# A selective scan on eight cores: dt*u made by GpSimd in fp32 and expanded by row-tiled fp32 matmuls

## Chip, cores and metric

One Trainium2 chip, all 8 cores, each with one image of the batch of 8. The metric is device microseconds of the slowest core. The engines are TensorE (PE), VectorE (DVE), ScalarE (ACT), GpSimd (POOL) and SyncE (SP, which issues the DMAs).

## What is computed

Two layers follow each other on an image of 64x64x192. Layer 0 is a state-space block with an MLP. Layer 1 splits the channels: the left 96 go through two 3x3 convolutions and a 1x1, the right 96 through a selective scan with 192 inner channels, 16 states and 4 directions over the 4096 pixels. The change touches the scan alone:

```python
delta = jax.nn.softplus(jnp.einsum('bkrl,kdr->bkdl', dts, dt_proj_w) + dt_proj_b[None, :, :, None])
A = -jnp.exp(A_logs)
def step(h, t):
    u_t, d_t, b_t, c_t = t
    h = jnp.exp(d_t[..., None] * A) * h + (d_t * u_t)[..., None] * b_t[:, :, None, :]
    return (h, jnp.einsum('bkdn,bkn->bkd', h, c_t))
```

`d_t * u_t` is the product that this change makes elsewhere. Here `u` is the image after a depthwise convolution and silu, in row order (directions 0 and 2) and in column order (1 and 3).

## The kernel before

Each core has phases a (layer 0's projection and convolution), b (its scan in chunks), c (gate and MLP), e (layer 1's input projection and depthwise convolution), f (dt and the drive dt*u), s (the scan), d (the left half), g and h (norm, gate, output). One list of steps, made by `order()` (L188), is walked by every engine: an engine carries out its part of each step in this order, and semaphores join them. So an instruction's place in its engine's queue is set by hand. In the list the streams of steps are laid beside the scan's slots: `streams` (L218) puts the f steps beside units 0 to 160, and the left half beside units 176 to 310. An f step pair `p` (0 to 15) makes two (direction, channel half, quarter of the pixels) blocks `u` of 96x1024 each, 32 blocks in all.

For one block in f: TensorE multiplies by dt's weights (`f_steps`), ScalarE takes relu, abs, exp and ln, GpSimd adds the two halves of the softplus in `f_soft` (L1886) into R0, which SP stores as `dld`. VectorE's `f_drive` (L1710, the instructions themselves at L1502) multiplies R0 by the image C1, which lies in tile RB (for directions 1 and 3 in C1T, the same tile read down its columns), into E0, and subtracts E0's upper 16 bits, giving E1. TensorE's `f_rest` (L942) subtracts E1's upper 16 bits with an identity and a minus-identity matmul. ScalarE's `f_rest` (L1342) copies the three bf16 parts into PP, and SP stores them as `ptd`. The three parts together are dt*u.

The scan has 384 units. A unit is 16 channels x 8 states = 128 partitions x 1024 pixels; four units share 32 channels (two channel groups, two state halves). For unit `u`:
- SP fetches dt, repeated over 8 partitions (`fetch_de`, ring of 3, one for two units), and the three parts of dt*u for 32 channels (`fetch_pt` L2137: three DMAs, one for four units, ring of 2).
- ScalarE makes the decay exp(dt*A) (`s_decay` L1359), 128x1024.
- TensorE expands dt*u from 32 channels to 128 partitions with the 0/1 matrix SELB: two bf16 matmuls of 512 columns with 96 rows used (the sum over rows adds the three parts) into PSUM tile PU (`s_expand` L953). PU has two buffers, so the expansion of unit u waits for the scan of u-2.
- VectorE multiplies PU by B (`s_input`, L1502) and runs the scan (L1750), which writes H, a ring of 4.
- GpSimd multiplies H by C (L1894) into HC, a ring of 3, and TensorE sums over states with 4 x 2 column-tiled fp32 matmul records into PY; ScalarE copies PY out after each fourth unit.

From unit 160 on, each fourth unit (`by_pool`, L77) is different: its expansion goes to two banks PB in two steps (`s_expand_to_bank` L962), ScalarE copies them to H, GpSimd multiplies by B (L1900), and VectorE only scans. Its decay lies in PU, so the expansion of the unit after it waits until the scan before it is done.

SP's issues stand in the same order: `s_slot` (L2195) issues fetches of later units, stores and the fetches for the left half between the f stores. Before the first scan SP fetches B and C, then `fetch_pt` for each of the ring, then three dt tiles.

Of the kernel before, what the change touches and what calls it, by code (L numbers as in the profile page):

```python
# [84 lines left out]
ND, NA, NH, NHC, NBR, NPT = 3, 2, 4, 3, 2, 2  # L85
# [3 lines left out]
NR, NL, NE, NE1, NX = 5, 4, 3, 4, 4  # L89
# [7 lines left out]
def parts(name, i):  # L97


    if name in ("a.load", "a.side", "b.fetch", "b.store", "c.load", "g.load", "h.load", "h.rest"):  # L100
# [12 lines left out]
        "f.steps": [TURN] * 4, "f.soft": [TURN] * 4, "f.drive": [TURN] * 4, "f.rest": [TURN] * 6,  # L113
# [74 lines left out]
def order():  # L188
# [24 lines left out]
    soon, half = drive.index(("f.rest", 2, 5)) + 1, drive.index(("f.rest", 7, 5)) + 1  # L213

    follow = [[(name, 1, q) for q in range(4)] for name in ("f.steps", "f.soft")]
    chain[0][14:14], chain[0][10:10] = follow[1], follow[0]
# [18 lines left out]
def emptied(name, i, p):  # L235
# [44 lines left out]
    if name == "f.rest" and p % 3 < 2:  # L280
        return [("f_x2", 2 * (2 * i + p // 3) + p % 3 + 1)]
# [7 lines left out]
def released(name, i, p):  # L289

    if name in ("d.conv1", "d.conv2", "d.conv3"):
        return name, i, 1 if name == "d.conv3" else 9
    if name == "f.rest" or name == "s":
        return name, i, 1 if name == "s" else p + 1
    if name in ("g.mean", "g.var"):
        return name, i, 2
    if name == "h.base":
        return "h.final", i, p + 1
    return name, i, p
# [24 lines left out]
           "f_wd f_xp f_xd f_dt f_st f_ex f_ln f_sp f_p f_x1 f_p1 f_d2 f_x2 "  # L324
# [94 lines left out]
def upper(t):  # L419

    return t.bitcast(BF)[..., 1::2]


# [13 lines left out]
class Tiles:  # L437


    def __init__(self, nc, A, ctx):  # L440
# [24 lines left out]
        self.ptd = dram("ptd", (4, 3, 192, L), BF)  # L465
# [8 lines left out]
        self.SELB = sb("SELB", [128, 512], BF)  # L474
        self.NEGB = sb("NEGB", [128, 128], BF)
        self.MINUS = sb("MINUS", [96, 96], BF)
# [8 lines left out]
        self.SEL = self.SELB[:, :].rearrange("p (g c) -> p g c", g=4)  # L485
# [7 lines left out]
        self.PTS = sb("PTS", [128, NPT * 512])  # L493
        self.PT = self.PTS[:, :].bitcast(BF).rearrange("p (n t) -> p n t", n=NPT)
# [16 lines left out]
        def both():  # L511
# [125 lines left out]
def strip(i):  # L637
# [10 lines left out]
    "f": [("f_dt", 64), ("f_xp", 16), ("f_sp", 32), ("f_p1", 32), ("f_x2", 64)],  # L648
# [8 lines left out]
    "f": [f"xd{j}" for j in range(NX)] + [f"pp{j}" for j in range(3)] + [f"dl{j}" for j in range(NDL)],  # L657
# [9 lines left out]
def tensor_steps(K, X):  # L667
# [371 lines left out]
    def h_final(i, p):  # L1039
# [8 lines left out]
        if p % 2:  # L1048
# [6 lines left out]
          "f.project": f_project, "f.steps": f_steps, "f.rest": f_rest, "s": s_slot, "g.mean": g_mean, "g.var": g_var,  # L1055
# [15 lines left out]
def scalar_steps(K, X):  # L1071
# [357 lines left out]
    def h_final(i, p):  # L1429
# [4 lines left out]
        if i >= 2:  # L1434
# [9 lines left out]
          "f.steps": f_steps, "f.soft": f_soft, "f.rest": f_rest, "s": s_slot, "g.mean": g_mean,  # L1444
# [4 lines left out]
def vector_setup(K):  # L1449
# [48 lines left out]
def vector_steps(K, X):  # L1498
# [892 lines left out]
```

## Time and profile before

| | us |
|---|---|
| median of 3 runs | 2570.28 |
| lowest, highest | 2560.8, 2592.07 |
| the profiled execution | 2596.68 |
| its span, first to last instruction, slowest core (core 4) | 2594.7 |
| spans of the eight cores | 2532.7 to 2594.7 |
| first scan, last scan start | 1061.6, 2540.7 |

The profile is of one execution and shows its slowest core. Times in it count from the span's start. An engine's busy time leaves out waits and DMA issues. Matmuls are pipelined, so the time from one matmul's start to the next one's says more than the duration of a record. An fp32 matmul is two records. All helpers' instructions carry the helper's line (L678 for matmuls, L1075 for ScalarE, L1502 for VectorE's two-input operations), so the tile names tell the steps apart: PU<-PTS,SELB is the expansion, PY<-SC,CB the reduction, PB<-RA,PX a convolution of the left half, PU<-PU,BRS the multiply by B.

### The profile page before, as it was taken

How to read it: one execution, taken by the hardware profiler on the slowest of the kernel's cores; microseconds unless marked ns; L12 is line 12 of the kernel's file. 1: busy time of each engine (PE TensorE's matmuls, PEld its weight loads, DVE VectorE, ACT ScalarE, POOL GpSimd, SP SyncE). 2: the span in 40 equal slices, each digit the busy share in tenths (PEclk: the TensorE clock that was granted, in tenths of full speed). 3: DMA queues.
4: the chain of work that ended last, by engine and by line, in shares of the span. 5: the costliest groups of instructions: out<-in, count | busy, mean ns of one | idle time of the engine just before them, and what ended most of it. 6: DMA issues, size and time to landing. Idle time of an engine off the chain costs nothing. (4 is left out here: it accounts for less than half of the span.)

```text
span 2594.7 us, 29468 instructions; the slowest of 8 cores (2532.7 to 2594.7 us)
## 1 busy us (share of the span) xinstructions
PE 1950.0 (75%) x9586; PEld 876.0 (34%) x9586; DVE 1834.9 (71%) x1539; ACT 1249.4 (48%) x2215; POOL 1417.6 (55%) x739
## 2 busy tenths in 40 slices
PE   7993989877899979567666665565678878756768
PEld 3552777763333323122111111111222222213315
DVE  3572444443222436599999999999999998998993
ACT  3552434331234456676665655654555554553542
POOL 1122555442101001367676777768898887877771
PEclk9885888787789989788887777676899898887775
DMA  3334222224213112646555555466645667567352
GB/s 87 117 115 70 89 95 86 86 83 154 91 49 107 33 43 86 187 131 177 139 151 156 141 152 148 122 178 159 154 129 144 151 161 176 137 162 178 93 141 71
DMA packets 174829, 319.94 MB, mean 123 GB/s; under 512 B 34220, under 2 KB 91800, under 8 KB 174680
## 3 DMA queue, kind: packets, MB, share of 16 engines
q1 hardware_dynamic: 174680, 318.07, 45.9%
q8 instruction: 79, 1.29, 0.2%
q14 instruction: 70, 0.57, 0.1%
HBM read 226.31 MB, written 91.68 MB: 123 GB/s over the span
## 5 line engine op out<-in xcount | busy, mean ns | idle before, releaser
L1894 POOL TENSOR_TENSOR SC<-SC,BRS 128x1024 f32<-128x1024 f32 x384 | 955.3, 2495 | 336.1 <-DVE SC L1750 240.4
L1750 DVE TENSOR_TENSOR_SCAN SC<-SC,CR,PU 128x1024 f32<-128x1024 f32 x244 | 572.6, 2347 | 46.5 <-ACT SC L1075 14.0
L678 PE MATMUL PU<-PTS,SELB 128*128 128x512 bf16 x656 | 244.5, 462 | 462.5 <-DVE SC L1750 442.9
L1075 ACT ACTIVATE SC<-SC,A 128x1024 f32<-128x1024 f32 x328 | 374.0, 1141 | 124.6 <-DMA SC<-dld 122.4
L1502 DVE TENSOR_TENSOR PU<-PU,BRS 128x1024 f32<-128x1024 f32 x328 | 397.1, 1211 | 24.0 <-PE PU L678 23.6
L678 PE MATMUL PY<-SC,CB 128*32 128x256 f32 x3072 | 292.6, 463 | 0.1
L678 PEld LDWEIGHTS PU<-PTS,SELB 128*128 128x128 bf16 x656 | 50.9, 102 | 679.5 <-issue 673.3
L678 PE MATMUL PU<-RA,RB 128*128 128x64 f32 (+3 forms) x774 | 248.4, 477 | 27.2 <-DVE RA L1502 26.5
L1750 DVE TENSOR_TENSOR_SCAN SC<-SC,PU 128x1024 f32<-128x1024 f32 x84 | 192.1, 2287 | 24.0 <-ACT SC L1075 13.3
L1839 POOL TENSOR_TENSOR RB<-RA,RB 128x768 f32<-128x768 f32 x64 | 116.2, 1816 | 161.2 <-issue 113.2
L678 PEld LDWEIGHTS PU<-RA,RB 128*128 128x128 f32 (+2 forms) x774 | 134.1, 222 | 124.6 <-issue 95.7
L678 PE MATMUL PB<-RA,PX 96*128 96x512 f32 x288 | 169.1, 677 | 0.6 <-ACT SC L1075 0.6
L678 PEld LDWEIGHTS PY<-SC,CB 128*32 128x32 f32 x3072 | 71.5, 120 | 227.6 <-issue 182.8
L1900 POOL TENSOR_TENSOR SC<-SC,BRS 128x1024 f32<-128x1024 f32 x56 | 132.0, 2357 | 11.6 <-ACT SC L1075 11.2
L1861 POOL TENSOR_TENSOR RA<-RA 128x1536 f32<-128x1536 f32 x8 | 27.4, 3420 | 201.3 <-DMA RA<-y0d 201.3
L1075 ACT ACTIVATE RA<-PB 32x128 f32<-32x128 f32 (+4 forms) x197 | 86.2, 438 | 87.6 <-PE PB L678 40.4
L1505 DVE SCALAR_TENSOR_TENSOR T<-RA,V,T 128x512 f32<-128x512 f32 x96 | 80.9, 843 | 64.2 <-POOL T L1800 61.6
L678 PE MATMUL PB<-RA,RB 128*128 128x64 f32 (+2 forms) x478 | 119.7, 403 | 1.9 <-issue 1.9
L1075 ACT ACTIVATE SC<-PB 128x512 f32<-128x512 f32 x112 | 61.8, 595 | 104.9 <-PE PB L678 80.9
L1075 ACT ACTIVATE RA<-PU 128x384 f32<-128x384 f32 (+2 forms) x194 | 74.7, 385 | 70.1 <-DVE PU L1502 46.3
L1800 POOL TENSOR_TENSOR T<-T,PX 128x512 f32<-128x512 f32 x24 | 31.7, 1321 | 137.7 <-ACT PX L1075 137.6
L1075 ACT ACTIVATE PU<-SC,A 128x1024 f32<-128x1024 f32 x56 | 62.5, 1116 | 88.9 <-DVE SC L1750 88.9
(285 smaller groups left out, 3275.3 us busy)
## 6 DMA issues: line engine op xcount, KB each, us to landing
SC<-dld SPq DMA_DIRECT2D x192, 512.0 KB
BRS<-bcd SPq DMA_DIRECT2D x64, 512.0 KB, 8.5
PTS<-ptd SPq DMA_DIRECT2D x288, 64.0 KB, 4.2
ptd<-RA SPq DMA_DIRECT2D x22, 576.0 KB, 4.0
y0d<-RA SPq DMA_DIRECT2D x64, 192.0 KB, 6.8
RA<-y0d SPq DMA_DIRECT2D x16, 768.0 KB, 6.3
yd<-YS SPq DMA_DIRECT2D x96, 128.0 KB, 3.8
tkd<-RB SPq DMA_DIRECT2D x32, 262.0 KB, 2.6
```

What stands on the lines that cost most here:

```text
L678: return nc.tensor.matmul(out, w, x, start=start, stop=stop, skip_group_check=True)
L1075: return ac.activation(out, in_, f, **kw)
L1502: return v.tensor_tensor(out, a, b, op)
L1505: return v.scalar_tensor_tensor(out, a, s, b, op0, op1)
L1750: v.tensor_tensor_scan(h, a, x, 0.0 if first else K.CR[:, gi:gi + 1], MUL, ADD).then_inc(S["s_scan"], 1)
L1800: po.tensor_tensor(o, o, o8, ADD).then_inc(S["side"], 1)
L1839: po.tensor_tensor(K.MM[u % 2].rearrange("p (h t) -> p h t", h=6), K.EE[u % 2].rearrange("p (h t) -> p h t", h=6), K.GS[u % 2].unsqueeze(1 ...
L1861: po.tensor_tensor(K.Y0, K.Y0, K.Y1, ADD).then_inc(S["c_ysum"], 1)
L1894: po.tensor_tensor(K.HC[:, w % NHC, :], K.H[:, w % NH, :], K.BR[:, (w // 24) % NBR, 1, w % 2, :], MUL).then_inc(S["s_mulC"], 1)
L1900: po.tensor_tensor(K.H[:, w % NH, :], K.H[:, w % NH, :], K.BR[:, (w // 24) % NBR, 0, w % 2, :], MUL).then_inc(S["po_mul"], 1)
```

## The change

The product is made by GpSimd, after its add for the same block, in fp32. It is stored to DRAM in fp32 as it is (`dtud`), the split into bf16 parts with its VectorE, TensorE and ScalarE instructions is gone, and E0 has five buffers. `fetch_pt` becomes one DMA for four units: 32 channels x 1024 pixels are laid as two halves of 512 pixels on two sets of 32 partitions; four slots are laid on 128 partitions by two column strips, and the fetch is issued four units earlier. The expansion of a half is an fp32 matmul with 32 rows, the two halves of a unit in different row tiles. The 0/1 matrix is repeated for all four row tiles.

```diff
-ND, NA, NH, NHC, NBR, NPT = 3, 2, 4, 3, 2, 2
+ND, NA, NH, NHC, NBR, NPT = 3, 2, 4, 3, 2, 4
-NR, NL, NE, NE1, NX = 5, 4, 3, 4, 4
+NR, NL, NE, NX = 5, 4, 5, 4
-        "f.steps": [TURN] * 4, "f.soft": [TURN] * 4, "f.drive": [TURN] * 4, "f.rest": [TURN] * 6,
+        "f.steps": [TURN] * 4, "f.soft": [TURN] * 4, "f.drive": [TURN] * 2, "f.rest": [TURN] * 2,
...
-        self.SELB = sb("SELB", [128, 512], BF)
+        SEL = sb("SEL", [128, 512])
-        self.PTS = sb("PTS", [128, NPT * 512])
-        self.PT = self.PTS[:, :].bitcast(BF).rearrange("p (n t) -> p n t", n=NPT)
+        self.PTS = sb("PTS", [128, NPT * 256])
...
+    def channels(self, u, q):
+
+        v = u // 4
+        rows, cols = slice(64 * (v % 2) + 32 * q, 64 * (v % 2) + 32 * q + 32), strip(v // 2 % (NPT // 2))
+        return self.SEL[rows, u % 4, :], self.PTS[rows, cols]
...
     def s_expand(u):
         v = u // 4
-        pe.wait_ge(S[f"pt{v % 2}"], 48 * (v // 2 + 1))
+        pe.wait_ge(S[f"pt{v % NPT}"], 16 * (v // NPT + 1))
         if u >= 2:
             pe.wait_ge(S["s_scan"], u - 1)
         for q in range(2):
-            t = mm(K.PU[:, u % 2, strip(q)], K.SEL[:, u % 4, :], K.PT[:, v % NPT, strip(q)], True, True)
+            sel, x = K.channels(u, q)
+            t = mm(K.PU[:, u % 2, strip(q)], sel, x, True, True)
         t.then_inc(S["s_PU"], 1)
...
+    def f_drive(p, part):
+        kk, v_ = p // 8, p % 8
+        q4, m = divmod(v_, 2)
+        u = 2 * p + part
+        r, e = K.R0[u % NR], K.E0[u % NE]
+        po.wait_ge(*X.at("f_sp", u + 1))
+        if u >= NE:
+            po.wait_ge(*X.at(f"pp{u % NE}", 16 * (u // NE)))
+        if kk == 0:
+            po.tensor_tensor(e, r, K.C1[:, m, q4 * 1024:(q4 + 1) * 1024], MUL).then_inc(S["f_p"], 1)
+        else:
+            po.tensor_tensor(e.rearrange("p (w h) -> p w h", h=64), r.rearrange("p (w h) -> p w h", h=64),
+                             K.C1T[:, m, q4 * 16:(q4 + 1) * 16, :], MUL).then_inc(S["f_p"], 1)
...
     def f_rest(p, part):
-        if part % 3 < 2:
-            return
-        u = 2 * p + part // 3
+        u = 2 * p + part
         k, rows, cols = place(u)
-        sp.wait_ge(*X.at("f_x2", 2 * u + 2))
-        sp.wait_ge(*X.at("f_p1", u + 1))
-        dma(K.ptd[k, :, rows, cols].rearrange("a c t -> c a t"), K.PP[u % 3], f"pp{u % 3}")
+        sp.wait_ge(*X.at("f_p", u + 1))
+        dma(K.dtud[k, cols.start // 1024, rows, :], K.E0[u % NE], f"pp{u % NE}")
...
-        for a in range(3):
-            dma(K.PT[32 * a:32 * a + 32, n % NPT, :],
-                K.ptd[k, a, 32 * d:32 * d + 32, c * 1024:(c + 1) * 1024], f"pt{n % 2}")
+        dma(K.PTS[64 * (n % 2):64 * (n % 2) + 64, strip(n // 2 % (NPT // 2))],
+            K.dtud[k, c, 32 * d:32 * d + 32, :].rearrange("r (q n) -> q r n", q=2), f"pt{n % NPT}")
...
-            for n in range(NPT):
+            for n in range(3):
                 fetch_pt(n)
...
-            if u % 4 == 2 and NPT <= (u + 6) // 4 < NU // 4:
-                fetch_pt((u + 6) // 4)
+            if u == 6:
+                fetch_pt(3)
+            if u % 4 == 2 and 4 <= (u + 10) // 4 < NU // 4:
+                fetch_pt((u + 10) // 4)
```

`s_expand_to_bank` changes in the same way as `s_expand`. VectorE's `f_drive` and the `f_rest` of TensorE and ScalarE are removed.

## Rows read from the trace of the kernel before

**Rows 1.** The page, its first part: busy us (share of the span) and instructions of each engine
```profile
PE 1950.0 (75%) x9586; PEld 876.0 (34%) x9586; DVE 1834.9 (71%) x1539; ACT 1249.4 (48%) x2215; POOL 1417.6 (55%) x739
```

**Rows 2.** Busy time by stretch: length, then each engine's busy us (instructions), granted clock, DMA
```profile
1062.00:1749.00 687.00, 448.33 (x1969) 127.89 (x1967) 648.53 (x377) 425.52 (x687) 486.69 (x188) 0.79 0.56 150
1806.00:2270.00 464.00, 359.31 (x1821) 118.89 (x1820) 439.87 (x246) 236.39 (x415) 407.20 (x175) 0.88 0.62 151
2270.00:2541.00 271.00, 177.95 (x1076) 74.70 (x1074) 254.07 (x153) 128.22 (x222) 200.73 (x85) 0.76 0.58 138
```

**Rows 3.** Groups by form, VectorE, 1062 to 1749: count, busy us, mean ns, idle before
```profile
L1750 DVE TENSOR_TENSOR_SCAN SC<-SC,CR,PU 128x1024 f32<-128x1024 f32 x112 | 262.8, 2347 | 20.7 <-ACT SC L1075 5.8 <-DVE PU L1502 0.5
L1502 DVE TENSOR_TENSOR PU<-PU,BRS 128x1024 f32<-128x1024 f32 x160 | 194.0, 1212 | 2.6 <-PE PU L678 2.5
...
L1502 DVE TENSOR_TENSOR RA<-RA 96x1024 f32<-96x1024 f32 x29 | 41.7, 1437 | 0.0
```

**Rows 4.** Busy time, VectorE's instructions that read RB (the products dt*u), 1062 to 1749
```profile
1062.00:1749.00 687.00, 58.43 (x28) 0.79 0.56 150
```

**Rows 5.** Order of time on VectorE, 2150 to 2170: start us, duration us
```profile
2156.89 1.21 DVE L1502 TENSOR_TENSOR PU<-PU,BRS 128x1024 f32<-128x1024 f32 x1
...
2160.50 1.21 DVE L1502 TENSOR_TENSOR PU<-PU,BRS 128x1024 f32<-128x1024 f32 x1
...
2164.10 1.21 DVE L1502 TENSOR_TENSOR PU<-PU,BRS 128x1024 f32<-128x1024 f32 x1
...
2167.70 2.33 DVE L1750 TENSOR_TENSOR_SCAN SC<-PU,CR,SC 128x1024 f32<-128x1024 f32 x1
2169.94 1.21 DVE L1502 TENSOR_TENSOR PU<-PU,BRS 128x1024 f32<-128x1024 f32 x1
```

**Rows 6.** Who VectorE waited for, 1062 to 1749: total us, times, longest
```profile
DVE SC L1750 <- ACT SC L1075: 12.8, 7, 4.1
```

**Rows 7.** Groups by form, TensorE, 1062 to 1749: the matmuls with IDENT and MINUS
```profile
L678 PE MATMUL PB<-RA,CB 96*96 96x512 f32 x120 | 78.5, 741 | 1.9 <-ACT XI L1075 1.3 <-ACT PX L1075 0.7
...
L678 PE MATMUL PB<-RA,MINUS 96*96 96x512 bf16 x60 | 26.2, 436 | 0.0
```

**Rows 8.** Groups by form, GpSimd, 1062 to 1749: multiply by C, one group of adds
```profile
L1894 POOL TENSOR_TENSOR SC<-SC,BRS 128x1024 f32<-128x1024 f32 x160 | 423.3, 2648 | 212.3 <-DVE SC L1750 169.4 <-PE PY L678 42.6
L1886 POOL TENSOR_TENSOR T<-T,XI 96x1024 f32<-96x1024 f32 x4 | 9.4, 2354 | 2.8 <-ACT XI L1075 2.8
```

**Rows 9.** Groups by form, GpSimd, 1900 to 2100: multiply by C
```profile
L1894 POOL TENSOR_TENSOR SC<-SC,BRS 128x1024 f32<-128x1024 f32 x61 | 143.1, 2359 | 22.1 <-PE PY L678 16.3 <-DVE SC L1750 5.5
```

**Rows 10.** Order of time on TensorE, 1960 to 1974: start us, duration us
```profile
1961.54 0.38 PE L678 MATMUL PB<-PTS,SELB 128*128 128x512 bf16 x1
1961.87 0.59 PE L678 MATMUL PU<-PTS,SELB 128*128 128x512 bf16 x2
1962.39 0.64 PE L678 MATMUL PY<-SC,CB 128*32 128x256 f32 x8
1962.96 1.13 PE L678 MATMUL PB<-RA,PX 96*128 96x512 f32 x2
1964.01 0.64 PE L678 MATMUL PY<-SC,CB 128*32 128x256 f32 x8
...
1969.07 1.00 PE L678 MATMUL PU<-PTS,SELB 128*128 128x512 bf16 x2 [3.37 <-DVE SC L1750]
1969.87 1.91 PE L678 MATMUL PB<-RA,PX 96*128 96x512 f32 x2
```

**Rows 11.** Order of time, 1000 to 1075, ahead of the first scan
```profile
1040.96 1.91 ACT L1075 ACTIVATE RB<-RB 96x2048 f32<-96x2048 f32 x1
...
1047.69 3.64 SPq L1929 DMA_DIRECT2D PTS<-ptd  x6
...
1060.41 1.15 ACT L1075 ACTIVATE SC<-SC,A 128x1024 f32<-128x1024 f32 x1 [16.24 <-DMA SC<-dld]
```

**Rows 12.** Busy time, 60 to 160 us
```profile
60.00:160.00 100.00, 99.52 (x340) 57.51 (x339) 57.85 (x75) 51.37 (x110) 18.39 (x14) 0.81 0.31 108
```

More of the change, by code:

```diff
@@ L212, in order @@
     first += listed(Order.layer0) + mlp[:mlp_end] + [("f.begin", 0, 0)]
-    soon, half = drive.index(("f.rest", 2, 5)) + 1, drive.index(("f.rest", 7, 5)) + 1
+    soon, half = drive.index(("f.rest", 2, 1)) + 1, drive.index(("f.rest", 7, 1)) + 1
     follow = [[(name, 1, q) for q in range(4)] for name in ("f.steps", "f.soft")]
-    chain[0][14:14], chain[0][10:10] = follow[1], follow[0]
+    chain[0][12:12], chain[0][10:10] = follow[1], follow[0]
     chain[1] = [step for step in chain[1] if step not in follow[0] + follow[1]]
@@ L292, in released @@
         return name, i, 1 if name == "d.conv3" else 9
-    if name == "f.rest" or name == "s":
-        return name, i, 1 if name == "s" else p + 1
+    if name == "s":
+        return name, i, 1
     if name in ("g.mean", "g.var"):
@@ L416, in take_over @@
             e.wait_ge(*self.at(name, of, phase))
-def upper(t):
-    return t.bitcast(BF)[..., 1::2]
 class Memory:
@@ L656 @@
     "e": ["zo0", "zo1"],
-    "f": [f"xd{j}" for j in range(NX)] + [f"pp{j}" for j in range(3)] + [f"dl{j}" for j in range(NDL)],
+    "f": [f"xd{j}" for j in range(NX)] + [f"pp{j}" for j in range(NE)] + [f"dl{j}" for j in range(NDL)],
     "h": ["ho0", "ho1"],
@@ L1054, in tensor_steps @@
           "e.begin": e_begin, "e.ln": e_ln, "e.inproj": e_inproj, "e.conv": e_conv,
-          "f.project": f_project, "f.steps": f_steps, "f.rest": f_rest, "s": s_slot, "g.mean": g_mean, "g.var": g_var,
+          "f.project": f_project, "f.steps": f_steps, "s": s_slot, "g.mean": g_mean, "g.var": g_var,
           "h.base": h_base, "h.final": h_final}
@@ L1443, in scalar_steps @@
           "e.inproj": e_inproj, "e.conv": e_conv, "f.begin": f_begin, "f.project": f_project,
-          "f.steps": f_steps, "f.soft": f_soft, "f.rest": f_rest, "s": s_slot, "g.mean": g_mean,
+          "f.steps": f_steps, "f.soft": f_soft, "s": s_slot, "g.mean": g_mean,
           "g.var": g_var, "h.gates": h_gates, "h.final": h_final}
@@ L2307, in _consts @@
                 red[d * 8 + n, g, g // 2 * 16 + d] = 1
-                for part in range(3):
+                for part in range(4):
                     sel[part * 32 + g // 2 * 16 + d, g, d * 8 + n] = 1
     put("red", red.reshape(128, 128))
-    put("sel", sel.reshape(96, 512))
+    put("sel", sel.reshape(128, 512))
     put("neg", np.where(i[None, :] >= i[:, None], 0.0, -1e30).astype(np.float32))
```

79 lines of the change are left out of this document (16 added, 63 removed).

## The prediction, made before the changed kernel was run

> **What bounds the kernel now.** I read the page first, then busy time by stretch, then VectorE's groups and waits in the scan stretch, then the order of time on VectorE and TensorE, and last the groups of GpSimd. In the page's busy line TensorE has the most (1950 us, 75%), VectorE 1835 (71%), GpSimd 1418 (55%) [rows 1]: no engine bounds the whole. By stretch it is plain [rows 2]. From 1062 us (first scan) to 1749 (about unit 160) VectorE is busy 648.5 of 687 us, TensorE 448, GpSimd 487. From 1806 to 2270 (the left half's convolutions beside the scan) VectorE has 440 of 464, GpSimd 407, TensorE 359 at a granted clock of 0.88. From 2270 to 2541 it is 254 of 271 against 178. So VectorE bounds 1062 to 2541, and a microsecond taken from its queue there is a microsecond of the kernel, until another engine comes up.
>
> What VectorE does in the first of these stretches [rows 3, 4]: 160 units, each one multiply by B (1.21 us) and one scan (2.35), and the 28 products dt*u (58.4 us together, 2.09 each) with 29 subtractions (41.7 us). A plain unit takes 3.60 us from start to start (2160.50 to 2164.10), four units with one made by GpSimd 13.05 (2156.89 to 2169.94) [rows 5]. 160 x 3.60 is 577; the stretch has 687; the other 110 are the products and subtractions (100.1, less some 6 by which neighbouring records overlap, so 94) and some 16 to 20 of waits, of which the largest is 12.8 for ScalarE's decays [rows 6].
>
> **What is removed.** 1. On VectorE, 57 instructions in the stretch: 94 us. Nothing else lies there beside them, so they count whole. 2. On TensorE, the identity and minus matmuls: 78.5 + 26.2 = 105 us in that stretch [rows 7]. TensorE is not the bound there, so nothing by itself; it makes room. 3. On ScalarE three copies for each product. It is busy 426 of 687 [rows 2] and gives nothing directly. 4. On SP's queue, two of three fetches for each group of four units, and one third of their bytes. They are hidden already, except at the start.
>
> **What is added to GpSimd.** 28 or 29 products in the stretch. No row has this product on GpSimd; nearest is its add of the same 96x1024 size, 2.35 us [rows 8]. Bounds: 2.35 below, and 4.7 (twice that) above for the 16 products of the second half, whose image is read down its columns, 256 bytes from element to element. I take 2.35, the only size-matched row. GpSimd's own multiply by C takes 2.65 in this stretch and 2.36 later [rows 8, 9], where VectorE has no instruction with both inputs in SBUF; the difference came from the products and subtractions that go. New load: 160 x 2.36 + 28 adds (188 instructions less 160 [rows 2, 8]) x 2.35 + 29 x 2.35 = 378 + 66 + 68 = 512 us, against VectorE's 577: 89%. Queued behind a product are the multiplies by C of later units; for them wait the reductions on TensorE and, four units later, the scan (4 buffers of states). Two extra instructions in a row make 4.7 us of delay, and four units give 14.4. So it fits, with some bubbles: 8 us taken (0 to 20). The stored product is now ready one step later on GpSimd's queue, and SP stands in it before it can issue later fetches of decays; the product stands at least a round of the woven order ahead of its store, some ten units, so nothing.
>
> The Trainium skill speaks against this part: GPSIMD Engine Reference, "Performance pitfalls for Q7 kernels", gives about half as much again for reads whose step is over 8 bytes. By it the 16 column products would take an estimated 3.5 us, and GpSimd 19 us more: 531 of 577 instead of 512. No row of before has such a read on GpSimd, so the trace can't say yet; this is the third rival's mechanism.
>
> **What is added to TensorE.** An expansion was two bf16 matmuls over 512 columns. A pair is 0.52 us before the next matmul starts (1961.87 to 1962.39), a single one for the bank 0.33 (1961.54 to 1961.87) [rows 10]. An fp32 matmul of 512 columns (two records) takes 1.05 from start to start (1962.96 to 1964.01), and 1.91 in the half-clock stretch at 1969.87 [rows 10]. Two in different row tiles: bounds 0.96 (side by side) and 1.9 (one after the other). No row has row tiles, but the reduction has four column tiles: its eight fp32 records of 256 columns leave after 0.57 us (1962.39 to 1962.96), where one after the other, by the conv's rate, they would need 2.1. So column tiles do run side by side; I take the same for rows, 1.0. A pair then costs 0.5 more. The single expansions to a bank stand apart, a conv matmul often between, and get no partner: 1.05 less 0.33, 0.72 each. For four units after 160: 3 x 0.5 + 2 x 0.72 = 2.9 us.
>
> By stretch:
> - 1062 to 1749: 448 - 105 + 160 x 0.5 = 423 us of some 600. Covered.
> - 1806 to 2270: 464 / 13.3 = 35 groups of four units, 35 x 2.9 = 102, so 359 + 102 = 461 of 464. That is at a clock of 0.88; the half-clock parts follow idle gaps (3.37 us idle ahead of the pair at 1969.07 [rows 10]), and with those gaps filled I give 22 us back (5% of the busy time, half of the 12% of clock that is lacking): 439, against VectorE's 35 x 13.05 = 457. TensorE at 96% with waits in order, GpSimd waiting for its reductions, and VectorE for both: I take 18 us lost here (0 to 60).
> - 2270 to 2541: 178 + 19 x 2.9 = 233 of 271. Covered, but not the latency. After GpSimd's unit the expansion may only start when the third scan ends (1969.07) and VectorE wants it at 1971.08, 2.0 us later (2.24 after the start of the third scan, 0.23 of them gone before TensorE starts) [rows 5, 10]. It took 1.00 at half clock; side by side fp32 takes 1.91. That just fits. 7 us for misses, here and in 1749 to 1806.
>
> **The start.** The first scan stands behind ScalarE's last silu of the image (1040.96) and then SP's issues: six for the products (3.64 us from 1047.69), then the decays, and the scan's decay waits for these until 1060.41 [rows 11]. Three issues instead of six give 1.8 us. VectorE and TensorE ahead of 1040 lose four products' subtractions and matmuls, worth another 5 us as both are full there. 7 us (2 to 12). What lies after 2541 doesn't change.
>
> **The sum.** -94 + 8 (first stretch) - 7 (start) + 18 + 7 = -68 on the profiled execution of 2596.7 us, whose span is 2594.7. That run stands 26 us above the median of the three, 2570.3; the terms are engine times, so I take the same 68 from the median: 2502, say 2500, 2.7% less. About 2% is what a measurement of this kernel can tell from no change.
>
> **The rivals.**
> 1. *TensorE absorbs it all* (chance 0.2): idle gaps fill at full clock and the convolutions stretch costs nothing. For it: all the clock lacks there is 12%; against it: three engines above 90%. -68 - 25 = -93: 2477.
> 2. *Row tiles run one after the other* (0.17). The pair takes 1.9 us, 3.6 at half clock. For it: no row of before has row tiles. Against it: the column tiles. Place: the expansion after GpSimd's unit, and TensorE's sum in the convolutions. Price: from 1806 to 2270, 105 pairs x 0.9 = 95 more: 439 + 95 = 534 against 464, so +70, and with the 18 of queueing +88; the first stretch is then 423 + 160 x 0.9 = 567 of 577, +25; in the cold stretches 3.6 against 2.0 of room, 1.6 x 23 groups, say half of them: +18. -101 + 8 + 88 + 25 + 18 = +38: 2608, slower than before. It decides as soon as a pair takes more than 2.0 us.
> 3. *GpSimd is the bound of the first stretch* (0.1): at 4.7 us for column products the second half of it (92 units) has 217 + 16 x 2.35 + 16 x 4.7 = 330 of 331 us, so some 15 us more: 2515.
> 4. *TensorE's clock is held down* (0.13). In 60 to 160 us TensorE is busy 99.5% at 0.81 granted [rows 12], flat, between its two levels of 1.2 and 2.4 GHz in the mean. If denser fp32 work brings this into the convolutions, 439 / 0.81 = 542 against 464: +78 in place of +18, and 8 elsewhere: 2570, no change. Against it: 1806 to 2270 has 0.88 with idle gaps that explain the lack. The Trainium skill, TensorE: Matmul & The Clock Gate, Part 1, has a current limiter that holds a die at 13/16 of the clock when three cores run dense matmuls; the 0.81 of this trace agrees with it.
>
> **How the numbers follow.** The forecast has 0.4, its own range 2480 to 2522. The low end of the whole range is rival 1 with GpSimd's bubbles gone too, 2464; the high end takes in rival 4 and most of rival 2: 2605. Faster by over 2% (below 2519): 0.8 of the forecast's 0.4, rival 1, 0.06 of rival 3: 0.58. Slower by over 2% (above 2622): 0.4 of rival 2, and 0.04 for a clock held down with queueing: 0.11. The rest, 0.31.
>
> **What would show it.** Unit period before unit 160 near 3.65 us and VectorE free of products; GpSimd busy about 85% there, its products at 2.35; GpSimd's multiply by C back at 2.36 throughout; a pair of expansions leaving after about 1.0 us, not 1.9; the groups of four in the convolutions at 13.5 to 13.9 us with TensorE over 90% busy. I am wrong if the pair takes 1.9 or more, if the column products take 4 us or more, or if VectorE waits for TensorE after every third scan.

## The result and the profile after

The changed kernel takes 2697.2 us (median; 2678.2 to 2733.4) against 2575.8 for the kernel before in the same comparison: ratio 1.0445, 95% interval 1.031 to 1.058. It is 4.5% slower, where 2.7% faster was forecast. Some executions of every kernel here fall into a slower state of the chip: medians and ranges in this text are over all executions, ratios and their intervals over the fast ones alone. The profiled execution took 2678.7 us, its span 2676.8 (core 7 is the slowest).

The page's busy line and VectorE's waits from the first scan to the last (who waited for whom: total us, times, longest), first of before and then of after, say where to look (the line numbers of after have moved: L674 is the matmul helper, L1471 VectorE's two-input helper, L1699 the scan):

```profile
PE 2281.8 (85%) x10162; PEld 943.7 (35%) x10162; DVE 1750.1 (65%) x1472; ACT 1155.0 (43%) x2086; POOL 1451.3 (54%) x771
```

```profile
DVE SC L1750 <- ACT SC L1075: 27.3, 13, 6.3
DVE PU L1502 <- PE PU L678: 5.8, 5, 1.9
```

```profile
DVE PU L1471 <- PE PU L674: 168.8, 91, 7.0
DVE SC L1699 <- ACT SC L1062: 66.6, 15, 13.3
```

TensorE's busy time rose from 1950 us to 2282, VectorE's fell from 1835 to 1750 [rows 1], and VectorE now waits 169 us for expansions, where it waited 5.8 before. Its waits for ScalarE's decays rose too, from 27 us to 67. The stretches of core 7 (busy us and instructions of TensorE, its weight loads, VectorE, ScalarE, GpSimd; then the granted clock, DMA share and GB/s), to be held against [rows 2]:

```profile
1027.00:1694.00 667.00, 552.58 (x2139) 145.43 (x2137) 565.06 (x325) 345.36 (x576) 519.05 (x220) 0.66 0.53 144
1694.00:2254.00 560.00, 519.62 (x2117) 153.09 (x2117) 458.01 (x257) 239.26 (x423) 419.82 (x181) 0.78 0.52 127
2254.00:2623.00 369.00, 338.86 (x1367) 123.72 (x1363) 294.08 (x171) 145.56 (x253) 230.26 (x97) 0.58 0.43 110
```

Before unit 163 VectorE is busy 565 us, as planned, but in 667 us; TensorE is busy 553, where my sum had 423, at a granted clock of 0.66 instead of 0.79. After 2254 TensorE is busy 339 of 369 us at a clock of 0.58.

The moment at which the first scan starts differs from core to core (1007 to 1062 us before, 1010 to 1030 after), so the text below compares stretches: "first" is from the first scan to the scan of unit 163, "convolutions" from there to the last convolution matmul of the left half, "last" from there to the start of the last scan. Lengths in us and granted clocks are medians over the eight cores of a profiled execution:

| run | first | convolutions | last | clock in the three | TensorE busy |
|---|---|---|---|---|---|
| before | 698 | 477 | 302 | 0.79, 0.86, 0.74 | 454, 367, 205 |
| after | 661 | 552 | 366 | 0.66, 0.79, 0.58 | 554, 516, 337 |
| e1_load_full | 704 | 483 | 304 | 0.86, 0.94, 0.87 | 495, 428, 235 |
| e2_load_rows32 | 756 | 620 | 364 | 0.63, 0.69, 0.58 | 674, 599, 342 |
| e3_bf16_expand | 623 | 542 | 314 | 0.62, 0.64, 0.59 | 391, 462, 232 |
| e4_one_row_tile | 866 | 834 | 475 | 0.57, 0.62, 0.54 | 854, 820, 464 |
| e5_product_rows128 | 617 | 489 | 311 | 0.73, 0.85, 0.73 | 383, 368, 211 |
| e6_product_rows32 | 619 | 580 | 323 | 0.59, 0.62, 0.54 | 459, 520, 276 |
| e7_pool_product | 701 | 481 | 304 | 0.78, 0.86, 0.74 | 447, 366, 206 |
| e8_dve_product | 712 | 547 | 368 | 0.63, 0.81, 0.58 | 574, 509, 340 |
| e9_plus_full | 696 | 584 | 386 | 0.76, 0.85, 0.64 | 617, 561, 362 |
| e10_two_parts | 621 | 476 | 303 | 0.82, 0.86, 0.76 | 433, 364, 202 |

So the change won 37 us in the first stretch (86 forecast) and lost 75 and 64 in the two others (18 and 7 forecast, with the stretch around unit 160). VectorE's waits in the three stretches, as medians over the cores, show where:

| run | for expansions (TensorE) | for decays (ScalarE) |
|---|---|---|
| before | 3, 3, 2 | 16, 6, 5 |
| after | 33, 69, 66 | 43, 11, 0 |
| e3_bf16_expand | 4, 56, 11 | 44, 14, 6 |
| e5_product_rows128 | 4, 4, 4 | 34, 17, 8 |
| e6_product_rows32 | 8, 93, 18 | 32, 10, 6 |
| e10_two_parts | 6, 3, 1 | 34, 5, 5 |

The waits for expansions account for nearly all of the loss in the convolutions and in the last stretch. In the first stretch the waits for decays are as large, and most of their rise is there in e5 and e10 too, where the kernel gains.

The order of time on TensorE (start us, duration us), once at full clock and once at half, answers to [rows 10]:

```profile
1974.96 1.13 PE L674 MATMUL PU<-PTS,SEL 32*128 32x512 f32 x4
1976.01 1.13 PE L674 MATMUL PB<-RA,PX 96*128 96x512 f32 x2
1977.07 0.64 PE L674 MATMUL PY<-SC,CB 128*32 128x256 f32 x8
1977.64 1.12 PE L674 MATMUL PB<-PTS,SEL 32*128 32x512 f32 x2
```

```profile
1200.24 2.08 PE L674 MATMUL PB<-T,RA 128*128 128x512 f32 x2
1202.25 2.08 PE L674 MATMUL PU<-PTS,SEL 32*128 32x512 f32 x4
1204.26 1.08 PE L674 MATMUL PY<-SC,CB 128*32 128x256 f32 x8
1205.27 2.08 PE L674 MATMUL PU<-PTS,SEL 32*128 32x512 f32 x4
```

A pair of fp32 expansions (four records) leaves after 1.05 us at full clock (1974.96 to 1976.01) and 2.01 at half (1202.25 to 1204.26). That is the time of one fp32 matmul of 512 columns: the two row tiles do run side by side. But in the second fence TensorE has no gap from 1200.24 on, and every instruction runs at half speed. This goes on for long. Thirty microseconds of the last stretch, as busy time and clock:

```profile
2300.00:2330.00 30.00, 30.00 (x104) 8.03 (x101) 22.57 (x14) 11.43 (x19) 18.16 (x8) 0.50 0.69 170
```

TensorE is busy 30.00 of 30 us and the granted clock is 0.50 throughout, its lower level of 1.2 GHz. I had explained the low clock of before by gaps; here it is low without any.

On VectorE (start us, duration us) the dense period of a unit is still 3.60 (1987.64 to 1991.24, as in [rows 5]), and then 4.50 to the next, because the expansion is late; the wait is on the right:

```profile
1987.64 1.20 DVE L1471 TENSOR_TENSOR PU<-PU,BRS 128x1024 f32<-128x1024 f32 x1
...
1991.24 1.21 DVE L1471 TENSOR_TENSOR PU<-PU,BRS 128x1024 f32<-128x1024 f32 x1
...
1995.74 1.23 DVE L1471 TENSOR_TENSOR PU<-PU,BRS 128x1024 f32<-128x1024 f32 x1 [0.81 <-PE PU L674]
```

GpSimd in the first stretch (groups by form: count, busy us, mean ns, idle before): its multiply by C is back at 2.35 us (2.65 in [rows 8]), products from row-order images take 2.36 and from column-order images 2.86:

```profile
L1857 POOL TENSOR_TENSOR SC<-SC,BRS 128x1024 f32<-128x1024 f32 x162 | 379.3, 2354 | 155.4 <-PE PY L674 96.4 <-DVE SC L1699 58.8
L1848 POOL TENSOR_TENSOR RA<-T,RB 96x1024 f32<-96x1024 f32 x7 | 20.0, 2856 | 0.0
L1846 POOL TENSOR_TENSOR RA<-T,RB 96x1024 f32<-96x1024 f32 x5 | 11.8, 2358 | 0.0
```

### The profile page after: what moved, and what is told of

The parts are those of the page before. It is cut to its first block, busy times and chain, and to the rows that moved or that the text cites. A ratio compares the mean times of both kernels' runs of the same rounds, so it can differ in the third digit from the quotient of the medians.

```text
span 2676.8 us, 30113 instructions; the slowest of 8 cores (2623.0 to 2676.8 us)
## 1 busy us (share of the span) xinstructions
PE 2281.8 (85%) x10162; PEld 943.7 (35%) x10162; DVE 1750.1 (65%) x1472; ACT 1155.0 (43%) x2086; POOL 1451.3 (54%) x771
## 4 chain that ended last, share of the span: by engine, by line
PE 35%; DVE 12%; issue 9%; DMA 6%; POOL 3%; ACT 2%; SPq 1%; DVEq 0%; ACTq 0%; POOLq 0%
PE PB L674 15%; PE PU L674 12%; PE PY L674 8%; DVE SC L1699 5%; DVE PU L1471 4%; DMA PA<-xcd 2%; DMA PA<-yd 2%; POOL SC L1857 2%; DMA SC<-dld 1%; SPq L1892 1%; DVE RA L1471 1%; DVE RB L1474 1%; ACT SC L1062 1%; DMA RA<-x1d 1%; ACT PU L1062 1%
## 5 line engine op out<-in xcount | busy, mean ns | idle before, releaser
L1857 POOL TENSOR_TENSOR SC<-SC,BRS 128x1024 f32<-128x1024 f32 x384 | 904.0, 2365 | 358.9 <-PE PY L674 255.9
L674 PE MATMUL PU<-PTS,SEL 32*128 32x512 f32 x1312 | 551.2, 884 | 167.1 <-DVE SC L1699 136.1
L1699 DVE TENSOR_TENSOR_SCAN SC<-SC,CR,PU 128x1024 f32<-128x1024 f32 x244 | 572.6, 2347 | 68.3 <-ACT SC L1062 35.5
L1471 DVE TENSOR_TENSOR PU<-PU,BRS 128x1024 f32<-128x1024 f32 x328 | 398.9, 1216 | 197.8 <-PE PU L674 196.8
L674 PE MATMUL PY<-SC,CB 128*32 128x256 f32 x3072 | 337.0, 527 | 2.7 <-ACT YS L1062 2.7
L674 PEld LDWEIGHTS PU<-PTS,SEL 32*128 32x128 f32 x1312 | 151.0, 249 | 431.1 <-issue 431.0
L674 PE MATMUL PU<-RA,RB 128*128 128x64 f32 (+3 forms) x774 | 228.7, 449 | 31.1 <-DVE RA L1471 27.9
L1699 DVE TENSOR_TENSOR_SCAN SC<-SC,PU 128x1024 f32<-128x1024 f32 x84 | 192.1, 2287 | 41.0 <-ACT SC L1062 31.0
L674 PEld LDWEIGHTS PY<-SC,CB 128*32 128x32 f32 x3072 | 76.2, 128 | 372.3 <-issue 307.8
L674 PE MATMUL PB<-RA,PX 96*128 96x512 f32 x288 | 189.3, 751 | 0.0
L1863 POOL TENSOR_TENSOR SC<-SC,BRS 128x1024 f32<-128x1024 f32 x56 | 132.1, 2359 | 75.9 <-ACT SC L1062 75.3
L674 PEld LDWEIGHTS PU<-RA,RB 128*128 128x128 f32 (+2 forms) x774 | 128.4, 215 | 117.1 <-issue 86.5
L674 PE MATMUL PB<-PTS,SEL 32*128 32x512 f32 x224 | 121.7, 888 | 0.0
L674 PE MATMUL PB<-RA,RB 128*128 128x64 f32 (+2 forms) x478 | 111.2, 382 | 1.9 <-issue 1.9
L674 PE MATMUL PY<-PA,CB 128*128 128x256 f32 x144 | 66.5, 554 | 46.0 <-ACT YS L1062 38.0
L1699 DVE TENSOR_TENSOR_SCAN SC<-PU,CR,SC 128x1024 f32<-128x1024 f32 x44 | 102.5, 2329 | 4.8 <-ACT PU L1062 4.7
L1062 ACT ACTIVATE YS<-PY 128x256 f32<-128x256 f32 x96 | 36.4, 379 | 156.2 <-PE PY L674 156.1
```

Of the source, the lines that this page charges most:

```text
L674: return nc.tensor.matmul(out, w, x, start=start, stop=stop, skip_group_check=True)
L1062: return ac.activation(out, in_, f, **kw)
L1471: return v.tensor_tensor(out, a, b, op)
L1699: v.tensor_tensor_scan(h, a, x, 0.0 if first else K.CR[:, gi:gi + 1], MUL, ADD).then_inc(S["s_scan"], 1)
L1857: po.tensor_tensor(K.HC[:, w % NHC, :], K.H[:, w % NH, :], K.BR[:, (w // 24) % NBR, 1, w % 2, :], MUL).then_inc(S["s_mulC"], 1)
L1863: po.tensor_tensor(K.H[:, w % NH, :], K.H[:, w % NH, :], K.BR[:, (w // 24) % NBR, 0, w % 2, :], MUL).then_inc(S["po_mul"], 1)
```

## The experiments

Theory R: the changed kernel is slow because its 32-row matmuls leave TensorE at 1.2 GHz; the added columns cost little. Theory L (the rival): TensorE's added time by itself is the loss, and the clock is low as in any stretch with waits. Where a run has ratios, they stand against the kernel before, run on the same chip.

**e1 and e2: the load in the kernel before, on all rows and on 32.**

```diff
-        for q in range(2):
-            t = mm(K.PU[:, u % 2, strip(q)], K.SEL[:, u % 4, :], K.PT[:, v % NPT, strip(q)], True, True)
+        for q in (0, 1, 0, 1):
+            t = mm(K.PU[:, u % 2, strip(q)], K.SEL[:, u % 4, :], K.PT[:, v % NPT, strip(q)], True, True)
...
-        mm(pb[:, :], K.SEL[:, u % 4, :], K.PT[:, v % NPT, strip(q)], True, True).then_inc(S["pe_bank"], 1)
+        for _ in range(4):
+            t = mm(pb[:, :], K.SEL[:, u % 4, :], K.PT[:, v % NPT, strip(q)], True, True)
+        t.then_inc(S["pe_bank"], 1)
```

e2 is the same with `K.SEL[0:32, ...]` and `K.PT[0:32, ...]` in both.

> The kernel before, with each bf16 expansion matmul into PU issued twice and each into a bank four times (the same result is written again). By the time of one from rows of before this is the TensorE time of the changed kernel's expansions (about 0.95 us for a pair at full clock, 0.9 for one half to a bank), but all 128 rows are in use, and VectorE still makes the products. Theory L (the change is slow by TensorE's added time alone): the granted clock falls as in the changed kernel, about 0.66 before unit 163, 0.79 in the convolutions, 0.58 after them, and the time is 2690 to 2760. Theory R (the changed kernel is slow because the clock stays at 1.2 GHz while its matmuls run on 32 rows; the added time alone is small): the clock stays at 0.78 or more, 0.88 and 0.78, and the time is 2590 to 2630.

> As e1, but each expansion matmul contracts over 32 rows only, so two of the three parts of dt*u are left out of the sum. Same columns and same number of matmuls as e1. Theory L: same time and clocks as e1 within 1%. Theory R: clock near 0.66, 0.79 and 0.58 in the three stretches, 60 us or more above e1.

e1: 2593.7 us, ratio 1.003 (0.998 to 1.007). e2: 2870.7 us, ratio 1.111 (1.102 to 1.120). Same instructions, same columns, 277 us apart. Busy time and clock by stretch, core 3 of each (e1 first):

```profile
1028.00:1730.00 702.00, 490.62 (x2328) 155.47 (x2326) 660.73 (x382) 431.19 (x696) 491.11 (x191) 0.88 0.56 149
1730.00:2213.00 483.00, 430.13 (x2262) 154.94 (x2263) 455.27 (x258) 243.46 (x425) 420.57 (x181) 0.94 0.62 152
2213.00:2515.00 302.00, 233.30 (x1462) 97.54 (x1461) 285.05 (x170) 146.73 (x254) 228.74 (x97) 0.87 0.56 139
```

```profile
1027.00:1789.00 762.00, 677.09 (x2329) 174.99 (x2328) 674.51 (x383) 431.60 (x695) 474.00 (x192) 0.62 0.52 138
1789.00:2411.00 622.00, 603.26 (x2262) 172.75 (x2260) 462.39 (x257) 240.50 (x425) 422.24 (x181) 0.68 0.47 118
2411.00:2787.00 376.00, 354.53 (x1421) 123.57 (x1420) 289.64 (x168) 145.25 (x252) 226.16 (x96) 0.55 0.45 111
```

With 128 rows the doubled expansions raise the granted clock above that of before (0.88, 0.94, 0.87), and TensorE has time over. With 32 rows the clock is 0.62, 0.68, 0.55, and TensorE is busy 97% of the convolutions. The load as such costs 14 us over the three stretches. Theory L falls for this kernel. The clocks of e2 are near R's figures in the first and last stretch and below them in the convolutions (0.69 in the median, 0.79 expected); the time of e2 is 277 us above e1, where I had given 60 as the least.

**e3: cheap expansions, still on 32 rows.**

```diff
-        SEL = sb("SEL", [128, 512])
+        SEL = sb("SEL", [128, 512], BF)
...
-        return self.SEL[rows, u % 4, :], self.PTS[rows, cols]
+        return self.SEL[rows, u % 4, :], self.PTS[rows, cols].bitcast(BF)[..., 1::2]
```

> The changed kernel with its expansions in bf16 from the upper 16 bits of the stored product, still on 32 rows in two row tiles; the lower 16 bits of dt*u are left out. What VectorE, GpSimd, ScalarE and SP do is as in the changed kernel. Both theories put the loss on the expansions and their wait; so the gain that the prediction gave to VectorE should appear: the stretch to unit 163 in 600 to 620 us instead of 661, the convolutions near 475, the whole at 2470 to 2510. If the loss comes from GpSimd or the fetches instead, it stays above 2600. Clock: theory R expects 0.70 or less before unit 163 though TensorE is busy for less; theory L about 0.75.

2588.7 us, ratio 1.004 (1.001 to 1.007): 80 us more than both theories expected. The first stretch is 623 us, so VectorE's gain is there (75 of the 86 forecast), though the clock is 0.62: in this stretch cheap expansions are enough. The convolutions are still 542 (about 475 expected), at a clock of 0.64: the expansions now cost nearly nothing, and the low clock slows the convolutions themselves, which have nothing to do with the change. So in the convolutions most of the loss stays when the expansions' length is taken away.

**e4: no overlap.**

```diff
-        rows, cols = slice(64 * (v % 2) + 32 * q, 64 * (v % 2) + 32 * q + 32), strip(v // 2 % (NPT // 2))
+        rows, cols = slice(32 * (v % 4), 32 * (v % 4) + 32), strip(q)
...
-        dma(K.PTS[64 * (n % 2):64 * (n % 2) + 64, strip(n // 2 % (NPT // 2))],
-            K.dtud[k, c, 32 * d:32 * d + 32, :].rearrange("r (q n) -> q r n", q=2), f"pt{n % NPT}")
+        dma(K.PTS[32 * (n % 4):32 * (n % 4) + 32, :], K.dtud[k, c, 32 * d:32 * d + 32, :], f"pt{n % NPT}")
```

> The changed kernel with both halves of a unit in the same row tile (slots laid on four sets of 32 rows, halves beside each other), so a unit's two expansion matmuls can't run side by side. A pair then leaves after 1.9 us at full clock and 3.6 at half, instead of 1.06 and 2.0. Both theories expect TensorE to bound every unit: 2900 to 3150. If it costs under 50 us, the row tiles' overlap is worth nothing here.

3282.1 us, ratio 1.275 (1.270 to 1.280), above the range that I gave. In order of time at full clock:

```profile
1201.86 0.64 PE L674 MATMUL PY<-SC,CB 128*32 128x256 f32 x8
...
1203.48 1.98 PE L674 MATMUL PU<-PTS,SEL 32*128 32x512 f32 x4
1205.39 0.70 PE L674 MATMUL PY<-PA,CB 128*128 128x256 f32 x2
```

The pair holds TensorE 1.91 us (1203.48 to 1205.39) instead of 1.05. The row tiles' overlap is worth some 585 us, at the clocks that these kernels get.

**e5 and e6: a cheap product, on 128 rows and on 32.** GpSimd writes bf16, and the 32 channels lie three times in the rows, as the three parts did. Beside the dtypes:

```diff
-        return self.SEL[rows, u % 4, :], self.PTS[rows, cols]
+        return self.SEL[:, u % 4, :], self.PT[:, v % NPT, strip(q)]
...
-    v.tensor_copy(K.SEL, c("sel").rearrange("p (g c) -> p g c", g=4))
+    v.memset(K.PT[96:128], 0.0)
+    for a, b in ((32, 64), (64, 128)):
+        v.memset(K.SEL[a:b], 0.0)
+    v.tensor_copy(K.SEL[0:32], c("sel")[0:32].rearrange("p (g c) -> p g c", g=4))
...
+        dma(K.PT[0:96, n % NPT, :],
+            K.dtud[k, c, 32 * d:32 * d + 32, :].unsqueeze(0).to_broadcast([3, 32, 1024]), f"pt{n % NPT}")
```

The ring has two slots and before's fetch times. e6 differs from e5 in one line: `return self.SEL[0:32, u % 4, :], self.PT[0:32, v % NPT, strip(q)]`.

> The changed kernel with the product rounded to bf16 by GpSimd as it is made (the lower 16 bits of dt*u are left out) and expanded by two bf16 matmuls one after the other over all 128 rows: the same 32 channels lie in three sets of rows, and the 0/1 matrix is zero but for the first. Theory R: the granted clock is near that of before (0.78 or more, 0.86, 0.76), the stretch to unit 163 takes 605 to 625 us, the convolutions 475 to 485, the stretch after them about 305: 2480 to 2510 in all. Theory L: the same, as TensorE's work is small.

> As e5 in everything (same data in the same places, same matmuls and columns), but each expansion matmul reads the first 32 rows only. Theory R: the clock falls to about 0.63 in all three stretches as in e3, the convolutions take 530 or more, 2560 to 2600 in all. Theory L: within 1% of e5.

e5: 2498.9 us, ratio 0.966 (0.961 to 0.972). e6: 2633.8 us, ratio 1.018 (1.012 to 1.024). The same data and columns, and 135 us apart, from the rows that a matmul with zeros in its weights reads. Neither has its halves in two row tiles, so it is the number of rows that counts and not the tiling. e5 lies in its range; e6 is above R's (2560 to 2600), with clocks of 0.59, 0.62 and 0.54 where 0.63 was expected. Order of time on TensorE in the convolutions, e5 and then e6:

```profile
1908.79 0.64 PE L674 MATMUL PY<-SC,CB 128*32 128x256 f32 x8
1909.36 0.39 PE L674 MATMUL PB<-PTS,SEL 128*128 128x512 bf16 x1
1909.58 1.02 PE L674 MATMUL PB<-RA,PX 96*128 96x512 f32 x2
...
1910.67 0.59 PE L674 MATMUL PU<-PTS,SEL 128*128 128x512 bf16 x2
1911.19 0.64 PE L674 MATMUL PY<-SC,CB 128*32 128x256 f32 x8
```

```profile
1901.91 2.08 PE L674 MATMUL PB<-RA,PX 96*128 96x512 f32 x2
1903.92 1.03 PE L674 MATMUL PU<-PTS,SEL 32*128 32x512 bf16 x2
1904.88 1.22 PE L674 MATMUL PY<-PA,CB 128*128 128x256 f32 x2
1906.03 1.08 PE L674 MATMUL PY<-SC,CB 128*32 128x256 f32 x8
```

In e5 the reduction leaves after 0.57 us and an expansion pair after 0.52, at full clock. In e6 a convolution matmul takes 2.01 (1901.91 to 1903.92), a pair 0.96, a reduction 1.01: all at half, with no gap. VectorE's work is the same in both (562 us busy in the first stretch, which is 617 and 619 long: at half clock the short expansions are still in time there, while the convolutions aren't).

**e7: GpSimd's product alone, in the kernel before.**

```diff
         v.wait_ge(*X.at("f_sp", u + 1))
-        if kk == 0:
-            tt(e, r, K.C1[:, m, q4 * 1024:(q4 + 1) * 1024], MUL).then_inc(S["f_p"], 1)
...
+        if kk == 0:
+            po.tensor_tensor(e, r, K.C1[:, m, q4 * 1024:(q4 + 1) * 1024], MUL).then_inc(S["f_p"], 1)
```

> One part alone: the kernel before with the multiply of dt*u on GpSimd, the subtraction still on VectorE, and the bf16 split, stores and expansions as before. VectorE loses 58 us of products before unit 163; its subtractions take 1.44 us as before; GpSimd's products 2.36 in rows and 2.86 in columns. Stretch to unit 163: 645 to 660 us instead of 698, the clock as before, everything after it as before: 2525 to 2545. If GpSimd is what slows the changed kernel, it is 2570 or more.

2587.9 us, ratio 1.0005 (0.996 to 1.005): no gain, where I expected some 40 us or more. It is in the range that I had given to GpSimd as what slows the changed kernel; e8 decides that. The groups of VectorE between 1062 and 1680 show where the gain went (core 5, the subtractions):

```profile
L1502 DVE TENSOR_TENSOR RA<-RA 96x1024 f32<-96x1024 f32 x26 | 84.3, 3241 | 12.7 <-POOL RA L1891 12.6
```

They take 3.24 us each where they took 1.44 [rows 3], and 12.6 us go in waits for GpSimd's products. The mean hides two kinds. In order of time, a long one in e7 with GpSimd's instructions beside it, and then a short one in the kernel before (core 4):

```profile
1140.74 4.67 POOL L1902 TENSOR_TENSOR SC<-SC,BRS 128x1024 f32<-128x1024 f32 x2
1141.31 5.18 DVE L1502 TENSOR_TENSOR RA<-RA 96x1024 f32<-96x1024 f32 x1
```

```profile
1155.05 1.20 DVE L1502 TENSOR_TENSOR RA<-RA 96x1024 f32<-96x1024 f32 x1
1155.21 3.25 POOL L1894 TENSOR_TENSOR SC<-SC,BRS 128x1024 f32<-128x1024 f32 x1 [1.19 <-DVE SC L1750]
```

A subtraction reads two operands from SBUF, and so does GpSimd's multiply. Where GpSimd is already in an instruction the subtraction is held, here past a second multiply as well: it ends 1.08 us after that one. Where the subtraction starts first it takes 1.20 us, and the multiply beside it 3.25 instead of 2.35. On each core 15 to 17 of the 26 or 27 subtractions of e7 are of the long kind, against 1 or 2 of 26 before. In the changed kernel the subtractions are gone, so this part pays only together with the end of the split.

**e8: the rest of the change, product on VectorE.** `f_drive` as in the change, but on `v` instead of `po`.

> The rest of the change without GpSimd's part: VectorE makes the product, everything else as in the changed kernel (fp32 through DRAM, row-tiled fp32 matmuls). If TensorE's low clock is the loss, the convolutions (551) and the stretch after them (366) stay as in the changed kernel, and the stretch to unit 163 goes from 661 up by at most the 58 us of products, less where VectorE waits for TensorE anyway: 670 to 720. In all 2690 to 2760. If GpSimd's load is the loss, it is below 2660.

2776.2 us, ratio 1.074 (1.064 to 1.083), slightly above my range. The convolutions and the last stretch stay (547 and 368 against 552 and 366), the first grows to 712. GpSimd's part is not the loss; it gives 51 us of the first stretch.

**e9: more work, on all rows.**

```diff
+        mm(K.PU[:, u % 2, 0:256], K.IDENT, K.CB[:, 0:256], True, True)
         for q in range(2):
             sel, x = K.channels(u, q)
```

> The changed kernel with one more fp32 matmul of 256 columns over all 128 rows (identity by constants, overwritten at once) ahead of each pair of expansions into PU: 328 more, about 0.45 us each at full clock, 0.9 at half. Theory R: the clock is above 0.75 before unit 163 and after the convolutions (0.66 and 0.58 in the changed kernel), and the added work costs less than the clock returns: 2600 to 2670. Theory L: TensorE has 150 to 290 us more to do and is already busy over 90% of the last two stretches: 2780 or more.

2795.5 us, ratio 1.080 (1.070 to 1.089). The clock did rise, to 0.76, 0.85 and 0.64, the first to R's figure and the last not. The time is L's. The added matmuls cost more than the clock gave back: on its slowest core VectorE waits 332.8 us for expansions, against 168.8 on that of the changed kernel (medians over the cores: 267 and 168):

```profile
DVE PU L1472 <- PE PU L674: 332.8, 162, 27.5
```

**e10: a version with two parts.** GpSimd multiplies in fp32; ScalarE copies the upper 16 bits; TensorE takes them from the product, and ScalarE rounds the rest to bf16; no third part. The expansion is that of before.

```diff
-        e1 = K.E1[u % NE1][:, strip(i)]
-        pe.wait_ge(*X.at("f_x1", u + 1))
+        e1 = K.E0[u % NE][:, strip(i)]
+        pe.wait_ge(*X.at("f_p", u + 1))
...
-            act(pp[:, 0, :], upper(K.E0[u % NE]), ACT.Copy)
-        if i == 1:
-            act(pp[:, 1, :], upper(K.E1[u % NE1]), ACT.Copy).then_inc(S["f_p1"], 1)
+            act(pp[:, 0, :], upper(K.E0[u % NE]), ACT.Copy).then_inc(S["f_p1"], 1)
...
-            act(pp[:, 2, strip(i - 1)], X.bank(("f.rest", p, part - 1))[0:96, :], ACT.Copy).then_inc(S["f_x2"], 1)
+            act(pp[:, 1, strip(i - 1)], X.bank(("f.rest", p, part - 1))[0:96, :], ACT.Copy).then_inc(S["f_x2"], 1)
```

> A version that might beat both with more of the product's bits than e5: the product on GpSimd in fp32, its upper 16 bits copied by ScalarE, the rest made by TensorE (identity and minus) and rounded to bf16 by ScalarE; the third part of the split is left out. Expansions are the two bf16 matmuls over 128 rows of before (the third set of rows holds the first part again, with zeros in the 0/1 matrix). VectorE has no product and no subtraction. By e5: stretch to unit 163 in 615 to 630 us, the convolutions 480 to 490, after them 303 to 312: 2500 to 2525. By theory L the same, as TensorE's load is that of before. If GpSimd's products alone slow something (e7 gained nothing), 2560 or more.

2529.3 us, ratio 0.973 (0.967 to 0.979). The median is 4 us above the range, the profiled execution (2509.9 us) inside it, and so are the first and the last stretch; the convolutions are 4 us better. By stretch (core 7):

```profile
1015.00:1636.00 621.00, 431.67 (x1998) 125.00 (x1997) 562.52 (x326) 402.12 (x666) 518.20 (x219) 0.82 0.59 159
1636.00:2121.00 485.00, 365.94 (x1830) 116.41 (x1830) 453.87 (x257) 241.01 (x425) 418.17 (x180) 0.86 0.62 151
2121.00:2424.00 303.00, 204.38 (x1209) 83.90 (x1208) 285.42 (x171) 145.53 (x252) 229.51 (x97) 0.75 0.57 139
```

The granted clock is that of before or better, the convolutions are as before, and the first stretch is 77 us shorter. It beats both kernels with some 16 bits of the product. e5, with 8 bits, has the lower ratio, but the two intervals overlap.

## Why the prediction was wrong

- **The reading of the bound, right.** VectorE bounds the scan, and its products and subtractions are 94 us of the first stretch. With cheap bf16 expansions that stretch is 75 to 81 us shorter (e3, e5, e6, e10), at clocks from 0.59 to 0.82; the forecast was 86.
- **GpSimd, right but for a size.** 519 us busy in the first stretch, 512 forecast. The column products took 2.86 us, 21% above the row products. I had taken 2.35; the Trainium skill's GPSIMD Engine Reference ("Performance pitfalls for Q7 kernels") has about half as much again, by which I had estimated 3.5; the measurement lies between, and it is what counts. The size changed nothing: e8 shows that this part gains. What I missed is that it gains nothing alone (e7).
- **The decays, put at nothing.** The prediction let SP's later fetches of decays wait for the stored product at no cost. VectorE's waits for decays in the first stretch rose from 16 us to 43, and to 32 to 44 in the four runs with a cheap expansion (27 in e8, where VectorE makes the product). The 8 us taken for GpSimd's bubbles don't cover this; which queue holds the decays back wasn't tried.
- **Row tiles side by side, right.** 1.05 us a pair at full clock, 1.0 taken; e4 excludes the second rival's mechanism, though its time (2608) was nearer than mine.
- **The step that failed: TensorE's clock.** The prediction took 0.5 us for each pair, a price at full clock, and said of the half-clock stretches that they "follow idle gaps" and that "with those gaps filled I give 22 us back". The runs show the opposite: with TensorE's gaps filled by 32-row matmuls the clock fell from 0.79, 0.86, 0.74 to 0.66, 0.79, 0.58 and stood at 0.50 for 30 us in which TensorE was never idle. The same columns over 128 rows (e1) raised it to 0.86, 0.94, 0.87. What it costs: TensorE's busy time was forecast to change by -25, +80 and +55 us in the three stretches, and it changed by +100, +149 and +132. "Covered" was wrong for the first and the last. In the first stretch a low clock alone doesn't lose the gain: cheap expansions are in time there at 0.62 and 0.59 (e3, e6). In the convolutions the clock alone does most of it: 542 and 580 us in e3 and e6, against 489 in e5.
- **The term for the convolutions**, 18 us, measured 75; **the last stretch**, 7, measured 64. The fourth rival named a clock held down, but as the flat 0.81 of [rows 12], found where TensorE ran full-height matmuls, and priced it at 68 us more than the sum. The mechanism here is another: long stretches at 0.50 beside others at 1.00. Of 159 slices of 10 us between 1030 and 2620 on core 7, 69 are at 0.50 and 31 at 1.00; before, on core 4, 7 and 32 of 148 are.
- **The start, the step from the image to the first scan.** 7 us were forecast, 5 from less work ahead of the silu and 1.8 from three issues fewer on SP. The first scan starts at 1024 us in the median over cores, 1020 before. On core 7 in order of time, first before and then after:

```profile
1000.03 1.91 ACT L1075 ACTIVATE RB<-RB 96x2048 f32<-96x2048 f32 x1
...
1007.50 5.28 SPq L1929 DMA_DIRECT2D PTS<-ptd  x6
1012.82 1.77 SPq L1929 DMA_DIRECT2D SC<-dld  x3
...
1023.19 1.15 ACT L1075 ACTIVATE SC<-SC,A 128x1024 f32<-128x1024 f32 x1 [19.94 <-DMA SC<-dld]
```

```profile
992.20 1.91 ACT L1062 ACTIVATE RB<-RB 96x2048 f32<-96x2048 f32 x1 [8.97 <-DVE RB L1471]
...
999.88 3.81 SPq L1892 DMA_DIRECT2D PTS<-dtud  x3
1003.74 10.67 SPq L1892 DMA_DIRECT2D SC<-dld  x3
...
1018.05 3.78 PE L674 MATMUL PU<-PTS,SEL 32*128 32x512 f32 x8 [30.82 <-DMA PTS<-dtud]
...
1026.12 1.15 ACT L1062 ACTIVATE SC<-SC,A 128x1024 f32<-128x1024 f32 x1 [30.71 <-DMA SC<-dld]
```

The silu is 7.8 us earlier, so the work ahead of it did shrink. The products' issues take 3.81 us instead of 5.28. But the three issues of the decays' dt behind them take 10.67 us where they took 1.77 (6.8 to 11.8 us over the cores, 1.8 to 2.8 before), and the first scan waits for the decay at 1026.12, which waits for this dt; TensorE had its data 8 us sooner. Why the issues took so long wasn't tried.

What stays open: no run made the expansions over a number of rows between 32 and 128, and the fp32 product expanded over 128 rows wasn't run. The pairs of runs that differ in the rows alone (e1 and e2, e5 and e6) are bf16, so how the changed kernel's own loss divides between the clock and the longer fp32 expansions isn't shown. e9 shows that a few full-height matmuls among the others lift the clock only in part.

## What to carry to other kernels

Before a matmul is cut to fewer rows, ask what the granted clock of its surroundings rests on: all other matmuls on the engine pay for it, here convolutions that the change never touched. In e5 the rows with zeros in the weights cost no time on TensorE (a pair leaves after 0.52 us at full clock, 0.53 in e6) and kept the clock up; they are worth 135 us there. And when an instruction is moved off VectorE to GpSimd, look at the instructions with two SBUF inputs that stay behind: unless they go too, they can be held by GpSimd's and give the gain back.

## What the runs showed of the hardware that was not expected

- TensorE can be busy without a break and be granted 0.50 of its clock, 1.2 GHz, for 30 us and more, where much of its work is matmuls on 32 rows. The Trainium skill, TensorE: Matmul & The Clock Gate, Part 1, says that activity releases the throttle; being busy was not enough here, and the measurement decides.
- More matmuls on all rows raised the mean granted clock (0.79 to 0.86, 0.86 to 0.94, 0.74 to 0.87 in e1), and doubling the expansions' matmuls cost 0.3% by the median, with an interval that holds zero.
- fp32 matmuls in two row tiles overlap fully: 1.05 us for two against 1.91 in one tile.
- VectorE's subtraction with two SBUF inputs went from 1.44 to 3.24 us in the mean when GpSimd took one more multiply for each (e7). It takes 1.20 us when it starts first, and otherwise ends about 1.1 us after GpSimd's instruction.
